# The last sequence's end in a fused transformer kernel: adding, normalising, transposing and storing each tile of 128 tokens by itself

### Which function is being tuned?

```python
x = x + attention(layernorm(x))            # 32 heads
x = x + experts(layernorm(x))              # 8 experts, top 2, and a shared one
x = x + delta_attention(layernorm(x))      # gated delta rule, 16 heads of 128
x = x + lut_ffn(layernorm(x))              # width 688, weights taken from 16 values

# end of delta_attention, for each token and head (o: 128 wide, g: its gate)
o = o * rsqrt(mean(o * o) + eps) * out_norm_w * silu(g)
return o.reshape(B, S, 16 * 128) @ o_w.T

# lut_ffn
return (silu(x @ gate.T) * (x @ up.T)) @ down.T
```

### Which lines change?

For the last sequence only (`final`):

- the sums of squares of unit 7: heads 0 and 1 stay on ScalarE, heads 2 and 3 go to VectorE (a product and a reduction);
- unit 7's gated heads are transposed into two banks and copied in two halves, so that the projection of heads 0 and 1 can start with the first;
- VectorE adds unit 6's projection ahead of gating unit 7, then normalises tile 0, while unit 7 of tile 1 is under way; tile 1 follows after its own add;
- the two tiles have their own transposes, banks and copies; the dummy matmuls are placed anew (4 ahead of the last transposes where 7 and 3 were, 13 between the two tiles' transposes and 1 behind them where 12 and 3 were);
- the last matmuls report tile by tile, and each tile is added and stored (128 KB) by itself.

```diff
@@ -1066,7 +1066,51 @@
         dve.wait_ge(x_added, NT * n_exp)
-def delta_layer(block, sem, C, ar, banks, x, dram, x_prev, prev_out, next_in, arrived=None):
+class FinalNorm:
+
+
+    def __init__(self, ar, sem, x):
+        self.x, self.arena = x, Arena(ar.tensor, WORK)
+        self.w = norm_buffers(self.arena)
+        self.moments, self.var_ready = sem("moments"), sem("var_ready")
+        self.rstd_ready, self.xn_ready = sem("rstd_ready"), sem("xn_ready")
+        self.xnT_psum, self.xnT_ready = sem("xnT_psum"), sem("xnT_ready")
+
+    def stats(self, dve, t):
+        w = self.w
+        dve.bn_stats(w["bn6"][:, t, :], self.x[:, t, :]).then_inc(self.moments, 1)
+        dve.wait_ge(self.moments, 2 * t + 1)
+        dve.bn_aggr(w["mean_var"][:, t, :], w["bn6"][:, t, :]).then_inc(self.moments, 1)
+        dve.wait_ge(self.moments, 2 * t + 2)
+        dve.tensor_scalar(w["var_eps"][:, t:t + 1], w["mean_var"][:, t, 1:2], LN_EPS, None,
+                          ALU.add).then_inc(self.var_ready, 1)
+
+    def rstd(self, pool, C, t):
+        pool.wait_ge(self.var_ready, t + 1)
+        pool.tensor_tensor(self.w["rstd"][:, t:t + 1], self.w["var_eps"][:, t:t + 1], C["neg_half"][:, 0:1],
+                           ALU.pow).then_inc(self.rstd_ready, 1)
+
+    def rows(self, dve, t):
+        w = self.w
+        dve.wait_ge(self.rstd_ready, t + 1)
+        dve.tensor_scalar(w["xn"][:, t, :], self.x[:, t, :], w["mean_var"][:, t, 0:1], w["rstd"][:, t:t + 1],
+                          ALU.subtract, ALU.mult).then_inc(self.xn_ready, 1)
+
+    def transposes(self, pe, C, bank, t):
+        pe.wait_ge(self.xn_ready, t + 1)
+        for k in range(KD):
+            mm = pe.transpose(bank[:, k * P:(k + 1) * P], self.w["xn"][:, t, k * P:(k + 1) * P],
+                              C["ident"])
+        mm.then_inc(self.xnT_psum, 1)
+
+    def copy(self, act, bank, t):
+        tokens = slice(t * P, (t + 1) * P)
+        act.wait_ge(self.xnT_psum, t + 1)
+        act.activation(self.w["xnT"][:, :, tokens], bank[:, 0:KD * P].rearrange("p (k n) -> p k n", k=KD),
+                       ACT.Copy).then_inc(self.xnT_ready, 1)
+
+
+def delta_layer(block, sem, C, ar, banks, x, dram, x_prev, prev_out, next_in, final, arrived=None):
@@ -1191,6 +1235,8 @@
     qs_ready, o_ready, sum_o_ready, rms_step, rms_ready = sem("qs_ready"), sem("o_ready"), sem("sum_o_ready"), sem("rms_step"), sem("rms_ready")
     gated_ready, gatedT_mm, gatedT_ready, y_mm, x_added = sem("gated_ready"), sem("gatedT_mm"), sem("gatedT_ready"), sem("y_mm"), sem("x_added")
     state_mm, state_ready = sem("state_mm"), sem("state_ready")
+    if final:
+        last_squares = sem("last_squares")
     if has_prev:
         prev_stats, prev_aggr, prev_var_ready, prev_rstd_ready = (
             sem("prev_stats"), sem("prev_aggr"), sem("prev_var_ready"), sem("prev_rstd_ready"))
@@ -1514,13 +1560,18 @@
         def transpose_gated(n):
             for r in range(DREP):
                 pe.wait_ge(gated_ready, DREP * n + r + 1)
-                mm = pe.transpose(banks[6][:, r * P:(r + 1) * P], o_gated[n % 2][:, r, :], C["ident"])
+                bank = banks[7] if final and n == len(units) - 1 and r >= DREP // 2 else banks[6]
+                mm = pe.transpose(bank[:, r * P:(r + 1) * P], o_gated[n % 2][:, r, :], C["ident"])
+                if final and n == len(units) - 1 and r == DREP // 2 - 1:
+                    mm.then_inc(gatedT_mm, 1)
             mm.then_inc(gatedT_mm, 1)
         def project_output(n):
             g, c = units[n]
             pe.wait_ge(gatedT_ready, n + 1)
             for r in range(DREP):
+                if final and n == len(units) - 1 and r == DREP // 2:
+                    pe.wait_ge(gatedT_ready, n + 2)
                 mm = pe.matmul(banks[4][:, 0:D], o_gatedT[:, r, :], C["o_w"][:, DREP * g + r, :],
                                start=(r == 0), stop=(r == DREP - 1))
             mm.then_inc(y_mm, 1)
@@ -1607,10 +1658,11 @@
                 project_output(n - 1)
         last = len(units) - 1
         pe.wait_ge(gatedT_ready, last)
-        keep_busy(pe, C, banks[5], 7)
+        keep_busy(pe, C, banks[5], 4 if final else 7)
         transpose_gated(last)
         pe.wait_ge(x_added, last)
-        keep_busy(pe, C, banks[5], 3)
+        if not final:
+            keep_busy(pe, C, banks[5], 3)
         project_output(last)
     @block.scalar
@@ -1775,7 +1827,7 @@
                 act.wait_ge(state_mm, g + 1)
                 act.activation(flat(state), banks[4], ACT.Copy).then_inc(state_ready, 1)
             act.wait_ge(o_ready, n + 1)
-            for r in range(DREP):
+            for r in range(DREP // 2 if final and f == len(units) else DREP):
                 act.wait_ge(sum_q_ready, DREP * min(f + 1, len(units)))
                 if n or r:
                     act.wait_ge(sum_o_ready, DREP * n + r)
@@ -1788,7 +1840,13 @@
                 conv_start(unit_step[n])
         if has_next:
             next_split.keys(act, 0)
-        copy_gated(len(units) - 1)
+        if final:
+            for half in range(2):
+                heads = slice(half * DREP // 2, (half + 1) * DREP // 2)
+                act.wait_ge(gatedT_mm, len(units) + half)
+                act.activation(o_gatedT[:, heads, :], bank4(banks[6 + half])[:, heads, :], ACT.Copy).then_inc(gatedT_ready, 1)
+        else:
+            copy_gated(len(units) - 1)
         if has_next:
             next_split.keys(act, 1)
             next_split.keys(act, 2)
@@ -2042,7 +2100,17 @@
             dve.tensor_scalar(rms_a, sum_q[n % 2], L2_EPS, DK * LN_EPS, ALU.add, ALU.mult).then_inc(rms_step, 1)
             if has_next and f == len(units):
                 rotate_next([1])
-            dve.wait_ge(sum_o_ready, DREP * (n + 1))
+            if final and f == len(units):
+                rest = slice(DREP // 2, DREP)
+                dve.wait_ge(o_ready, n + 1)
+                dve.tensor_tensor(scaled[:, rest, :], o_gated[n % 2][:, rest, :], o_gated[n % 2][:, rest, :],
+                                  ALU.mult).then_inc(last_squares, 1)
+                dve.wait_ge(last_squares, 1)
+                dve.tensor_reduce(sum_o[:, rest], scaled[:, rest, :], AX.X, ALU.add).then_inc(last_squares, 1)
+                dve.wait_ge(last_squares, 2)
+                dve.wait_ge(sum_o_ready, DREP * n + DREP // 2)
+            else:
+                dve.wait_ge(sum_o_ready, DREP * (n + 1))
             dve.wait_ge(rms_step, 2 * n + 1)
             if n:
                 dve.wait_ge(rms_ready, n)
@@ -2055,45 +2123,55 @@
         if has_next:
             next_split.scale_keys(dve)
             next_split.queries(dve, 0)
-        gate_output(len(units) - 1)
-        add_output(len(units) - 2)
+        if final:
+            add_output(len(units) - 2)
+            gate_output(len(units) - 1)
+            dve.wait_ge(x_added, len(units) - 1)
+            final.stats(dve, 0)
+            final.rows(dve, 0)
+        else:
+            gate_output(len(units) - 1)
+            add_output(len(units) - 2)
         if has_next:
             for part in range(2):
                 next_split.rests(dve, part)
                 next_split.queries(dve, part + 1)
         add_output(len(units) - 1)
         dve.wait_ge(x_added, len(units))
-
-
-def lut_layer(block, sem, C, ar, banks, x, x_out, before):
-
-    ar.at = 0
-    w = norm_buffers(ar)
-    gate = [ar.take(SEQ) for _ in range(2)]
-    hT = [ar.take(SEQ) for _ in range(2)]
-
-    stats, aggr, var_ready = sem("stats"), sem("aggr"), sem("var_ready")
-    rstd_ready, xn_ready, xnT_psum, xnT_ready = sem("rstd_ready"), sem("xn_ready"), sem("xnT_psum"), sem("xnT_ready")
+        if final:
+            final.stats(dve, 1)
+            final.rows(dve, 1)
+
+
+def lut_layer(block, sem, C, banks, x, x_out, before, final):
+
+    xnT = final.w["xnT"]
+    gate = [final.arena.take(SEQ) for _ in range(2)]
+    hT = [final.arena.take(SEQ) for _ in range(2)]
+
     up_mm, gate_ready, hT_ready, down_mm, x_done = (
         sem("up_mm"), sem("gate_ready"), sem("hT_ready"), sem("down_mm"), sem("x_done"))
     stored = C["stored"]
     @block.sync
     def _(sp):
-        sp.wait_ge(x_done, NT)
-        sp.dma_start(x_out, x[:, :, :]).then_inc(stored, 16)
-        sp.wait_ge(stored, 16 * (before + 1))
+        for t in range(NT):
+            sp.wait_ge(x_done, t + 1)
+            sp.dma_start(x_out[:, t, :], x[:, t, :]).then_inc(stored, 16)
+        sp.wait_ge(stored, 16 * (before + NT))
     @block.gpsimd
     def _(pool):
-        norm_rstd(pool, C, w, var_ready, rstd_ready)
+        for t in range(NT):
+            final.rstd(pool, C, t)
     @block.tensor
     def _(pe):
-        keep_busy(pe, C, banks[5], 12)
-        norm_transpose(pe, C, w, banks[0], xn_ready, xnT_psum)
-        keep_busy(pe, C, banks[5], 3)
-        pe.wait_ge(xnT_ready, 1)
+        final.transposes(pe, C, banks[0], 0)
+        keep_busy(pe, C, banks[5], 13)
+        final.transposes(pe, C, banks[1], 1)
```

(22 more changed lines are left out.)

### Where does the old version spend its time?

How to read it: one execution, slowest core, us unless ns; L and a number is a source line. 1 busy time by engine, 2 the same in 40 slices (tenths; PEclk the granted TensorE clock), 3 DMA queues, 4 the chain that set the end, 5 groups by cost and what they waited for, 6 DMA issues and landing times. The chain is left out here.

```text
span 567.1 us, 11179 instructions; the slowest of 8 cores (556.3 to 567.1 us)
## 1 busy us (share of the span) xinstructions
PE 481.5 (85%) x3856; PEld 350.1 (62%) x3856; DVE 419.6 (74%) x1198; ACT 318.5 (56%) x953; POOL 117.0 (21%) x127
## 2 busy tenths in 40 slices
PE   3867897798777899998987977987799999998897
PEld 1546575695552556686766755954685567777665
DVE  3975895786679878888786957956799588896521
ACT  0422893484762458786557943638632578685521
POOL 3000100670210013432400006812100032234100
PEclk9888899999887799999998999989889999999999
DMA  7872888000010300000000000000100200000000
GB/s 170 201 175 67 246 253 291 2 1 1 7 47 0 75 1 1 2 20 2 2 1 1 2 2 0 1 2 5 47 0 38 57 2 2 2 1 3 1 0 18
DMA packets 29895, 24.77 MB, mean 44 GB/s; under 512 B 17616, under 2 KB 28048, under 8 KB 29072
## 3 DMA queue, kind: packets, MB, share of 16 engines
q1 hardware_dynamic: 27216, 21.98, 14.4%
q10 hardware_dynamic: 2624, 2.08, 1.4%
HBM read 20.53 MB, written 2.82 MB: 41 GB/s over the span
## 5 line engine op out<-in xcount | busy, mean ns | idle before, releaser
L1293 POOL TENSOR_TENSOR work<-work,neg_half 128x4 f32<-128x4 f32 x16 | 16.5, 1031 | 112.0 <-DVE work L2049 112.0
L1398 PE MATMUL bank<-g_w,work 128*128 128x512 f32 x56 | 31.4, 700 | 9.3 <-DVE work L1959 5.8
L1959 DVE TENSOR_TENSOR work<-work 128x110 f32<-128x110 f32 (+20 forms) x236 | 38.5, 238 | 0.1
L348 PE MATMUL bank<-ident 128*128 128x512 bf16 x151 | 36.9, 380 | 0.0
L1807 DVE SCALAR_TENSOR_TENSOR work<-bank,conv_w,work 128x253 f32<-128x253 f32 (+2 forms) x72 | 29.3, 472 | 6.0 <-ACT work L1624 6.0
L268 PE MATMUL bank<-lut_one_hot,lut_diag 128*32 128x344 bf16 (+1 forms) x648 | 26.2, 322 | 8.6 <-DVE lut_one_hot L293 6.5
L1807 DVE SCALAR_TENSOR_TENSOR work<-psum_scores,conv_w,work 128x253 f32<-128x253 f32 (+2 forms) x72 | 29.1, 473 | 3.4 <-ACT work L1624 3.3
L1524 PE MATMUL bank<-o_w,work 128*128 128x256 f32 x128 | 30.5, 381 | 0.8 <-ACT work L1747 0.8
L1262 POOL TENSOR_TENSOR work<-work 128x512 f32<-128x512 f32 x16 | 21.5, 1342 | 45.3 <-ACT work L1667 45.3
L365 POOL TENSOR_TENSOR work<-work,neg_half 128x2 f32<-128x2 f32 x8 | 5.7, 715 | 116.2 <-DVE work L359 116.2
L268 PEld LDWEIGHTS bank<-lut_one_hot,lut_diag 128*32 128x32 bf16 x648 | 20.2, 105 | 15.3 <-issue 10.8
(11 more groups left out here) (284 smaller groups left out, 1307.0 us busy)
## 6 DMA issues: line engine op xcount, KB each, us to landing
qkv_w<-in_qkv_wT SPq DMA_DIRECT2D x1, 3072.0 KB, 22.4
gate_up<-in_gate_up SPq DMA_DIRECT2D x1, 2304.0 KB, 12.2
lut_index_bf<-scratch_index SPq DMA_DIRECT2D x12, 172.0 KB, 5.0
g_w<-in_g_wT SPq DMA_DIRECT2D x1, 2048.0 KB, 25.4
o_w<-in_o_wT SPq DMA_DIRECT2D x1, 2048.0 KB, 13.5
lut_index_bf<-scratch_index SPq DMA_DIRECT2D x12, 128.0 KB, 3.9
down<-in_down SPq DMA_DIRECT2D x1, 1152.0 KB, 16.6
work<-scratch_kk SPq DMA_DIRECT2D x8, 128.0 KB, 2.7
```

Source lines behind the costliest of these rows:

```text
L348: pe.matmul(bank, ones_and_zeros[:, 0:P], spread(ones_and_zeros, 1, 2), start=True, stop=True)
L1293: pool.tensor_tensor(rms, rms_b, C["neg_half"][:, 0:DREP], ALU.pow).then_inc(rms_ready, 1)
L1398: mm = pe.matmul(gate_bank[n], w["xnT"][:, k, chunk(c)], C["g_w"][:, k, g * 512:(g + 1) * 512], start=(k == 0), stop=(k == KD - 1))
L1959: dve.tensor_tensor(out, a, b, op).then_inc(inv_part[part], 1)
```

### How fast was the old version?

| | before |
|---|---|
| time, median of 3 executions | 565.33 us (563.34 to 566.97) |
| the profiled execution's own time | 568.81 us |
| its span on the slowest core, core 3 | 567.1 us |
| spans of the 8 cores | 556.3 to 567.1 us |
| mean granted TensorE clock, core 3 | 0.956 of full speed |
| TensorE busy, 534.10 to 538.02 us | 3.14 of 3.92 us |
| TensorE busy, 538.02 to 542.26 us | 4.24 of 4.24 us |
| TensorE busy, 542.26 to 546.82 us | 3.97 of 4.56 us |
| TensorE busy, 546.82 to 563.15 us | 16.33 of 16.33 us |
| from 563.15 us to the end | 3.95 us, VectorE busy 0.75 |

### What did the forecast say?

The prediction took the last 33 us of a 567 us span, a chain of dependent steps, as what the change shortens: 0.6 + 0.9 + 0.5 + 0.7 = 2.7 us less, giving 562.6 us, range 560.6 to 564.9.

### What happened to the run time?

The edit saved 0.56% of the run time.

| | before | after |
|---|---|---|
| time, median of 13 executions each | 564.95 us | 561.13 us |
| ratio after to before, 95% interval | | 0.9944 (0.992 to 0.9968) |
| span of the profiled execution, slowest core | 567.1 us (core 3) | 559.8 us (core 4) |
| spans of the 8 cores | 556.3 to 567.1 us | 550.1 to 559.8 us |
| the tail, median of the 8 cores | 33.00 us | 30.03 us |

The kernel got 0.56% faster, by the ratio about 3.2 us of 565 (1.8 to 4.5). The ratio leaves disturbed executions out, so it isn't exactly that of the medians.

What follows compares the result with a forecast made beforehand.

Steps and rivals of the forecast that it cites:

- Squares: Last unit's sums of squares: about 0.9 us less, part lost as gating waits for the previous unit's add; 0.6 us counted.
- Halves: Last unit's copy and projection: first four of eight matmuls run while the later heads are gated, 0.9 us.
- Normalisation: Between last projection and feed-forward layer: one tile left, TensorE's queue with 13 dummy matmuls sets the time, 0.5 us gained.
- Last add and store: Kernel's end: first add under the last matmuls 0.4 us, last store of 128 KB instead of 256 KB 0.3 us.
- The adverse case: Tile 0's normalisation delays the last add; idle TensorE lowers the feed-forward clock, a third at half speed 5 us; 568 us.

### Why was the prediction right?

**The main cause.** The kernel got faster because four steps of one chain at its end got shorter. By "the tail" is meant the time from VectorE's add that finishes the last unit's output to the end of the span; nothing else runs there that could hide a step, and it went from 33.00 to 30.03 us. Undone one by one, the parts of the change made it longer by 0.67 (squares on two engines), 0.75 (gated heads copied in halves), 0.86 (tile 0 normalised early) and 0.70 us (last add and store by tile), 2.98 us together. The prediction had 2.7 us and 562.6 us; measured were a ratio of 0.9944 (0.992 to 0.9968), which is 3.2 us, and a median of 561.13 us. The mechanism held in three of the four terms, the sizes of two were off, and one step of the reasoning was wrong. That the sum came so near is in part luck: the halves were counted 0.15 us too high and the normalisation 0.4 us too low.

**Squares: right, with its loss.** The prediction took 0.9 us for the earlier power, of which 0.6 us would arrive, since the gating would now wait for the add of the unit before. The power started 0.91 us earlier and the gating 0.69 us. With the squares back on ScalarE alone, the tail grew by 0.67 us.

**Halves: the gain came, but not by the step that was named.** The prediction said that the first four of eight projection matmuls would run while the later heads are gated, 0.9 us. None did. Behind the gating of the first two heads still stand their transposes and ScalarE's copy, which took 0.38 us and ended at 534.41 us, when the gating of all four (533.00 to 534.14 us) was already over; the projection began at 534.56 us, the same distance behind the copy as with a single copy. The gain is that this copy starts 0.52 us sooner, behind two heads instead of four, and is 0.22 us shorter. With one copy again the projection started 2.29 instead of 1.56 us behind the start of gating, and the tail grew by 0.75 us.

**Normalisation: the right limit, mis-sized.** The prediction held that TensorE's own queue, with 13 dummy matmuls ahead of tile 1's transposes, would set the time from the last projection's end to the first feed-forward matmul, and counted 0.5 us; it was 0.88 us (4.60 to 3.72), and 0.86 us when this part alone was undone. The limit is confirmed: with 9 dummies this time shrank to 3.37 us. Of the 0.38 us by which the term was short, 0.27 are in the dummies: the prediction put their end 3.3 us behind the projection, and it was 3.03 us (539.55 less 536.52). Its price of a dummy came from a row of 12 that lasts 2.75 us, 0.23 us each, but such a row holds a lone dummy's 0.38 us and eleven spacings of 0.216 us; in the chain of waits the 13 are 2.81 us and the transposes ahead of them 0.22 us. The other 0.11 us lies behind the dummies, where the counted 0.5 us left 0.8 us to the feed-forward layer and 0.69 us were measured.

**Last add and store: right.** 0.7 us were counted (0.4 for the add under the last matmuls, 0.3 for half the bytes); 0.72 us were measured and 0.70 us with this part alone undone, of which 0.34 us is the earlier issue and the rest, about 0.4 us, the shorter store.

**The adverse case didn't come.** It had tile 0's normalisation holding the last add up, and a lower clock in the feed-forward layer. The scaled rows of tile 0 were done at 535.95 us, 0.6 us before the add could start, and the feed-forward matmuls took 16.33 us on all eight cores, at a granted clock of 1.00 on the slowest. The clock part was real in kind: with no dummy matmul between the tiles, TensorE was idle for 2.24 us and the same matmuls took 18.02 us on six cores of eight, at a granted clock of 0.60 in the first 3.5 us. Nine dummies were enough in one execution; how few would do in every one was not tried.

### What carries over to other kernels?

At the end of a kernel with nothing left to hide behind, a split by tile is worth the sum of its pieces, each to be read at its own wait; ask for each what comes last once the present limit is gone, since a power that started 0.91 us earlier gave 0.69 us here. Before counting work as running under another engine's work, follow its first operand through every step: two gated heads had still to be transposed and copied, and that took longer than gating the other two. Take the price of a repeated matmul from the chain of waits or from the spacing, and not from a row's duration over its count. Dummy matmuls that keep the clock up have a price as soon as they end behind the data; here 13 cost 0.35 us, and leaving them out cost 1.69 us on six cores of eight.

### What did the runs show of the hardware that was not expected?

The clock after a short idle isn't the same on all cores of one execution. With TensorE idle for 2.24 us on each of them, six cores ran the feed-forward layer in 18.02 us and two in 16.33 us, though the instructions and their order were alike. The kernel before has such a difference too, with no idle time of TensorE over 0.55 us between the last projection and that layer: six cores took 16.33 us and two 17.1, at a granted clock of 0.86 in their last 5.9 us. What sets a core apart stays open.

The tail is far steadier than the whole: in the changed kernel its length varied by 0.1 us over eight cores, while their spans varied by 9.7 us (550.1 to 559.8 us). A change of a few microseconds is thus far better read from a stretch of the trace than from one pair of spans.
